# VectorE sums key tiles 6 and 7 of each softmax half, and the score maxima are dealt unevenly over the steps

**Profile.** The page is one execution under the profiler, slowest core; times in us unless marked ns, Lnnn a source line. Parts: engine busy times, 40 slices in busy tenths (PEclk is TensorE's granted clock), DMA queues, the critical chain, the costliest instruction groups (busy, mean ns, idle before and its releaser), DMA issues. The chain is left out here.

```text
span 1485.0 us, 24458 instructions
## 1 busy us (share of the span) xinstructions
PE 1437.2 (97%) x7600; PEld 888.9 (60%) x7600; DVE 972.9 (66%) x1593; ACT 797.5 (54%) x1448; POOL 930.7 (63%) x386
## 2 busy tenths in 40 slices
PE   6999999989999999999999999999999979999996
PEld 4887888854444554444445545544444358888885
DVE  5434434867776776776767767767664457888884
ACT  5323232125666676666766766766667734444442
POOL 0000000007878878878888788788788737888883
PEclk9999999999999999999999999999999989999998
DMA  7476544742404404414413422422400423443430
GB/s 272 163 200 252 179 174 156 198 144 51 97 29 108 108 19 107 109 33 92 117 39 80 114 56 64 115 66 53 115 10 21 140 69 104 127 136 119 136 103 37
DMA packets 116331, 160.07 MB, mean 108 GB/s; under 512 B 15237, under 2 KB 66053, under 8 KB 116229
## 3 DMA queue, kind: packets, MB, share of 16 engines
q1 hardware_dynamic: 116232, 158.79, 38.4%
HBM read 98.92 MB, written 59.24 MB: 107 GB/s over the span
## 5 line engine op out<-in xcount | busy, mean ns | idle before, releaser
L607 DVE TENSOR_REDUCE m_nmax<-m_pm 128x1 f32<-128x1024 f32 x512 | 602.8, 1218 | 235.7 <-PE m_pm L592 233.6
L883 ACT ACTIVATE a_probs<-a_s 128x512 f32<-128x512 f32 x960 | 524.0, 598 | 194.6 <-PE a_s L947 176.5
L861 POOL TENSOR_TENSOR a_acc_p<-a_acc_p,a_probs 128x2048 f32<-128x2048 f32 x124 | 571.4, 4608 | 12.4 <-ACT a_probs L883 1.0
L947 PE MATMUL a_s<-m_q,m_k 98*128 98x512 f32 x960 | 367.7, 424 | 6.4 <-DVE a_ones L936 4.3
L592 PE MATMUL m_pm<-m_k,m_q 96*128 96x512 f32 x1024 | 324.8, 399 | 3.1 <-DVE m_nmax L607 3.1
L947 PEld LDWEIGHTS a_s<-m_q,m_k 98*128 98x128 f32 x960 | 180.8, 189 | 241.9 <-ACT a_probs L883 178.5
L861 POOL TENSOR_TENSOR a_acc_p<-a_probs 128x2048 f32<-128x2048 f32 x32 | 146.7, 4584 | 220.5 <-ACT a_probs L883 220.5
L957 PE MATMUL a_o<-a_probs,a_vs 128*32 128x512 f32 x2048 | 273.6, 606 | 0.7 <-ACT a_probs L883 0.7
L592 PEld LDWEIGHTS m_pm<-m_k,m_q 96*128 96x128 f32 x1024 | 191.7, 190 | 44.2 <-DVE m_nmax L607 6.6
L241 POOL TENSOR_TENSOR q_rstd<-q_veps,q_mhalf 128x4 f32<-128x4 f32 x8 | 8.1, 1013 | 229.1 <-DVE q_veps L316 229.1
L77 PE MATMUL q_pp<-q_xT_hi,q_w_hi 128*128 128x512 f32 x256 | 103.8, 405 | 1.4 <-DVE q_xT_lo L324 1.4
(11 more groups left out here) (121 smaller groups left out, 1872.6 us busy)
## 6 DMA issues: line engine op xcount, KB each, us to landing
qk_hi<-q_o_hi SPq DMA_DIRECT2D x64, 256.0 KB, 2.3
qk_lo<-q_o_lo SPq DMA_DIRECT2D x64, 256.0 KB, 2.5
m_q<-qk_hi SPq DMA_DIRECT2D x32, 512.0 KB, 6.5
m_k<-qk_hi SPq DMA_DIRECT2D x32, 512.0 KB, 13.5
v_d<-q_o_v SPq DMA_DIRECT2D x32, 256.0 KB, 2.3
m_q<-qk_lo SPq DMA_DIRECT2D x16, 512.0 KB, 8.9
m_k<-qk_lo SPq DMA_DIRECT2D x16, 512.0 KB, 13.0
a_vs<-v_d SPq DMA_DIRECT2D x16, 512.0 KB, 15.0
```

The source lines that it names most:

```text
L607: self.nc.vector.tensor_reduce(self.nmax[:, r, m:m + 1], self.pm[:, m % 2], AX.X, ALU.max, negate=True).then_inc(self.taken[m % 2], 1)
L861: nc.gpsimd.tensor_tensor(acc_p[:, h], before, probs[:, (ESTEPS * r + s) % SLOTS], ALU.add).then_inc(padd_done, 1)
L883: nc.scalar.activation(probs[:, (ESTEPS * r + s) % SLOTS, h], score_bank(u, s, h), ACT.Exp, scale=SCALE).then_inc(s_taken, 1)
L947: nc.tensor.matmul(score_bank(u, s, h), mx.k[r][0:STACK, h, kt * P:(kt + 1) * P], mx.q[r][0:STACK, h, half * QH:(half + 1) * QH], start=Tr ...
```

**Timings so far.**

- median of 3 runs: 1486.08 us
- profiled execution, span: 1486.85 us, 1485.0 us
- busy PE / DVE / ACT / POOL: 1437.2 / 972.9 / 797.5 / 930.7 us
- DVE maxima, L607, x512: 602.8 us, 1218 ns each
- ACT exponentials, L883, x960: 524.0 us, 598 ns each
- PE column sums of tiles 6 and 7, L979, x480: 57.0 us, 592 ns each
- window 600 to 700 us: PE / DVE / ACT / POOL busy: 100.00 / 69.96 / 67.63 / 82.98 us

**Computes.**

```python
def attn(x):                                   # 16 heads of 32
    q, k, v = split(x @ Wq.T + bq), split(x @ Wk.T + bk), split(x @ Wv.T + bv)
    scores = einsum('bhqd,bhkd->bhqk', q, k) * 32 ** -0.5
    return merge(softmax(scores) @ v) @ Wo.T + bo

def ffn(x):                                    # 8 experts of rank 16, the best 2 of each token
    wmat = top2_gates(softmax(x @ gate_w.T)) * 16.0
    h = einsum('th,erh->etr', x, A) * wmat.T[:, :, None]
    return x @ W.T + einsum('etr,eor->to', h, B)

x = x + layernorm(attn(layernorm(x)))
x = x + layernorm(ffn(layernorm(x)))
```

**Change tried.** The tiles 6 and 7 of a half are added by VectorE into a new tile `acc_d`, one tensor_reduce for each head, in steps 8 to 11 of the unit (half 0) and 0 to 3 of the next (half 1). TensorE sums `acc_d` in place of the two tiles. The exponential that reuses a slot of tile 6 or 7 waits for the tensor_reduce of its head, in place of TensorE's sum. `SUM0` and `SUM1` move from steps 10 and 2 to 12 and 4. The maxima tiles per step go from two each to the list `MAXIMA`.

```diff
--- before.py
+++ after.py
@@ -467,7 +467,6 @@
 ESTEPS = 2 * KT
 RING = 3
 OPERAND = HG * S * 4
-MPER = 2
 LEAD = 4
 ROWS = ESTEPS - LEAD
 AHEAD = 1
@@ -476,10 +475,12 @@
 LOAD_AFTER = 2
 
 
-BY_PE, BY_PE_LAST = (6, 7), (3, 5, 6, 7)
-BY_POOL, BY_POOL_LAST = (tuple(kt for kt in range(KT) if kt not in d) for d in (BY_PE, BY_PE_LAST))
+BY_DVE, BY_PE_LAST = (6, 7), (3, 5, 6, 7)
+BY_POOL, BY_POOL_LAST = (tuple(kt for kt in range(KT) if kt not in d) for d in (BY_DVE, BY_PE_LAST))
+MAXIMA = (1, 2, 1, 2, 3, 2, 3, 2, 1, 2, 1, 2, 3, 3, 2, 2)
+assert sum(MAXIMA) == MSTEPS
 LAST = UNITS - 1
-SUM0, SUM1 = 10, 2
+SUM0, SUM1 = 12, 4
 SUSES = ESTEPS * HG + 2
 assert SUSES % SBANKS == 0
 
@@ -487,10 +488,10 @@
 def maxima_of(step, first):
 
     if step >= ESTEPS - LEAD:
-        return [(2, MPER * (step - ESTEPS + LEAD) + m) for m in range(MPER)]
+        return [(2, sum(MAXIMA[ROWS:step]) + m) for m in range(MAXIMA[step])]
     if first:
         return [(1, m) for m in range(MSTEPS) if m * ROWS // MSTEPS == step]
-    return [(1, MPER * (step + LEAD) + m) for m in range(MPER)]
+    return [(1, sum(MAXIMA[ROWS:]) + sum(MAXIMA[:step]) + m) for m in range(MAXIMA[step])]
 
 
 def score_use(u, s, h):
@@ -514,6 +515,11 @@
     tiles = BY_POOL_LAST if is_last(u) else BY_POOL
     before = 2 * u * (len(BY_POOL) - 1) + h * (len(tiles) - 1)
     return before + max(1, tiles.index(kt))
+
+
+def pair_summed(u, h, head):
+
+    return 2 * HG * u + HG * h + head + 1
 
 
 def summed_last(h, kt):
@@ -719,6 +725,7 @@
         ones = sb("a_ones", [P, DH])
         probs = sb("a_probs", [P, SLOTS, HG, QH])
         acc_p = sb("a_acc_p", [P, 2, HG, QH])
+        acc_d = sb("a_acc_d", [P, HG, QH])
         po_sb = sb("a_po_sb", [P, 2, QH])
         den = sb("a_den", [P, 2, QH])
         den_c = sb("a_den_c", [P, RC])
@@ -732,6 +739,7 @@
         pv_done = sem("a_pv_done")
         padd_done = sem("a_padd_done")
         tile_summed = sem("a_tile_summed")
+        dsum_done = sem("a_dsum_done")
         po_taken = sem("a_po_taken")
         o_out, den_out, rec_out = ffn.o_out, ffn.den_out, ffn.rec_out
         den_in = sem("a_den_in")
@@ -872,10 +880,11 @@
                 if exists(old_u):
                     if is_last(old_u) and old_kt in BY_PE_LAST:
                         act.wait_ge(tile_summed, summed_last(old_h, old_kt))
-                    elif not is_last(old_u) and old_kt in BY_PE:
-                        act.wait_ge(s_done, sum_use(old_u, old_h))
+                    elif not is_last(old_u) and old_kt in BY_DVE:
+                        return lambda head: act.wait_ge(dsum_done, pair_summed(old_u, old_h, head))
                     else:
                         act.wait_ge(padd_done, added(old_u, old_h, old_kt))
+                return lambda head: None
 
             def exponential(u, r, s, h):
                 use = score_use(u, s, h)
@@ -895,8 +904,9 @@
 
             def unit(u, r, turn):
                 for s in range(ESTEPS):
-                    slot_free(u, s)
+                    head_free = slot_free(u, s)
                     for h in range(HG):
+                        head_free(h)
                         exponential(u, r, s, h)
 
                         if h == 1 and s == 0 and exists(u - 1):
@@ -919,6 +929,19 @@
                 wait(dve, rec_out, DMA * u)
                 nc.vector.reciprocal(rec_c[:, :], den_c[:, :]).then_inc(rec_done, 1)
 
+            def sum_pair(u, r, h, head):
+
+                first = (ESTEPS * r + KT * h + BY_DVE[0]) % SLOTS
+                assert first + 1 < SLOTS
+                if head == 0:
+                    dve.wait_ge(s_taken, score_use(u, KT * h + BY_DVE[1], HG - 1))
+                    if h:
+                        dve.wait_ge(s_done, sum_use(u, 0))
+                    elif exists(u - 1):
+                        dve.wait_ge(s_done, sum_use(u - 1, 1))
+                nc.vector.tensor_reduce(acc_d[:, head], probs[:, first:first + 2, head].rearrange("p s q -> p q s"),
+                                        AX.X, ALU.add).then_inc(dsum_done, 1)
+
             def unit(u, r, turn):
                 for s in range(ESTEPS):
                     early, late = maxima_tiles(u, s)
@@ -926,6 +949,10 @@
                         mx.reduce_tile(dve, u + offset, (r + offset) % RING, m)
                     if s == ROWS and exists(u + 1):
                         mx.split_rows(dve, u + 1)
+                    if s < HG and exists(u - 1):
+                        sum_pair(u - 1, (r - 1) % RING, 1, s)
+                    if KT <= s < KT + HG and not is_last(u):
+                        sum_pair(u, r, 0, s - KT)
                     for offset, m in late:
                         mx.reduce_tile(dve, u + offset, (r + offset) % RING, m)
                     if s == SUM1 + 7 and exists(u - 1):
@@ -973,7 +1000,9 @@
                 pd = sum_bank(u, h)
                 if not is_last(u):
                     pe.wait_ge(s_taken, sum_use(u, h) - SBANKS)
-                alone = [] if is_last(u) else [probs[:, (ESTEPS * r + KT * h + kt) % SLOTS] for kt in BY_PE]
+                alone = [] if is_last(u) else [acc_d]
+                if not is_last(u):
+                    pe.wait_ge(dsum_done, pair_summed(u, h, HG - 1))
                 for n, tile in enumerate(alone):
                     for head in range(HG):
                         nc.tensor.matmul(pd[head * DH:(head + 1) * DH, :], ones[:, :], tile[:, head],
```

**Forecast.** TensorE was taken to set the pace, its losses and waits lengthening the kernel one for one: 1486 - 26 + 35 + 12 = 1507, and a little for the transposition, 1509 us; range 1495 to 1528, slower 0.88.

**Outcome.** Slower: a run takes 3.8% more time than it did.

The changed kernel takes 1543.1 us (median of four runs, 1541.89 to 1544.24) where the kernel before took 1486.36 us in the same runs: a ratio of 1.0378, with a 95% interval of 1.0365 to 1.0390. The direction is the one forecast; the size, 57 us, is more than twice the forecast 23 us and outside the range.

A forecast was written before the change was run, and what follows sets the result against it.

The forecast's parts named there:

- Removal of one of the two column sums: On TensorE, one column sum remains of two tiles summed alone: 0.86 us saved per half unit, 25.8 us over 30 halves.
- The three-tile steps: Steps with three maxima tiles: TensorE waits on VectorE for the first bank, losing 0.63 us at some 56 new places, 35 us.
- The rival in the prediction: Sums fit VectorE's gaps at thinned steps, triple steps lose nothing, the whole saving shows: 1460 us; faster was given 0.08.
- the one-tile steps: Steps with one maxima tile: no loss counted for them; a tile of two matmuls was taken as worth about 0.47 us.
- The late exponential: In steps with sums, the last exponential waits for VectorE's sum of its head: 0.4 us at 29 places, 12 us lost.
- the transposition: Transposition of the rows, now followed by two tiles: may cost a few us more, taking the sum from 1507 to 1509 us.

**Why the prediction had the direction right and the size wrong.**

**The main cause.** The kernel became slower mainly because of the uneven list of maxima tiles: put alone into the kernel before, with the sums left on TensorE, it took 1545.65 us against 1487.92. In a unit TensorE loses 4.1 us to it and gains 1.7 us from the column sums that it no longer makes. The list is not the whole of it: with the sums on VectorE and two tiles in every step the kernel still took 1515.36 us, since VectorE then falls behind in the steps with sums. Each part alone makes the kernel slower, and taking the list out of the changed kernel wins back 28 of its 57 us.

**Removal of one of the two column sums, 26 us: right.** It was forecast at 0.86 us a half unit on the path, and the timeline after shows one sum of 0.86 us where two took 1.72. The gain is there and is paid away elsewhere.

**The three-tile steps, 0.63 us each at 56 places, 35 us: right, with the cause named.** Two late tiles fill both PSUM banks, and the next early tile needs the first of them before VectorE's 1.2 us reduction is through. The steps measured 4.17 us after, as they had in the first unit before. With the reductions cut to half their length and TensorE's work left as it was, such a step fell to 3.64 us and the kernel with the list alone from 1545.65 to 1512.63 us; 4.4 us of this fall lie in unit 0, which has such steps without the list. The rival in the prediction, that VectorE would have caught up in the longer steps and the steps with three tiles would lose nothing, fell: with the list alone VectorE was idle for 0.71 us before the three tiles, and the step took 4.17 us all the same.

**What failed first: the one-tile steps were taken to give back a whole tile.** The sum counted no loss where a step has one maxima tile; it let each shrink by 0.47 us, from 3.07 to 2.60. They took 2.88 to 2.97 us. In such a step of the changed kernel (707.46 to 710.35 us) the weighted sum waits for the exponentials of heads 2 and 3: 0.53 us from the start of the score matmul to the first exponential, 1.14 us for two of them, 0.22 us to the weighted sum, and 1.00 us for that itself (707.46 to 708.46), which is 2.89. TensorE has too little work in between to cover this: the trace shows it idle for 0.20 us there, released by the exponentials. With VectorE's reductions half as long this wait stayed (0.17 us); no run made the exponentials shorter. The loss is 0.33 us on average at 56 places, 18 us, the largest term that the sum lacked. The row for it was on the page before: exponentials of 598 ns each, two back to back.

**What failed second: the last unit.** The prediction priced every unit alike. In the last one VectorE's queue holds the split of the feed-forward weights between the sums; TensorE waited 9.9 us there once, and directly after it, at a granted clock of 0.50, two column sums took 1.9 us each in place of 1.04. With the split moved behind the sums the clock stayed at 1.00 there and the kernel took 1531.76 us, 11 us less.

**The late exponential, 0.4 us at 29 places, 12 us: mechanism right, size too large.** The exponential that reuses a slot of key tile 6 or 7 now waits for VectorE's sum. With the uneven list this cost 0.14 to 0.16 us a time, about 4 us. With two tiles in every step it cost 1.27 us a time, so the list does what it is shaped for.

**A pause of ScalarE that no step foresaw.** In unit 13, the first behind the loop of units 1 to 12, ScalarE stood 7.5 us (1.8 before), and that unit grew by 6.5 us more than the others. All three kernels with the sums on VectorE had it (7.2 to 7.5 us); with the list alone, at either length of the reductions, it was 1.8 to 1.9 us. So it goes with the sums. They change the programs of ScalarE, VectorE and TensorE, and which of these it belongs to is not shown. In each of the six traces one 8 KB packet of the instruction queue q14 starts within this pause. Where the pause is short, the packet starts 0.3 us into it and is the only transfer; where it is long, the packet starts 5.1 to 5.4 us into it, and the loads of the next operands fill the DMA engines throughout. A wait for instructions behind these loads would fit this, but no run moved the one or the other, or undid the waits head by head alone, so the cause stays open.

Together, from the kernel after: -26 + 36 for the three-tile steps, + 18 for the one-tile steps, + 3 for the transposition (0.18 us in 14 units), + 4 for the late exponentials, + 11 for the last unit and what follows it (356.3 - 345.0 from the last transposition to the end), + 6.5 for ScalarE's pause: 53 us of the 55 us between the two profiled spans.

**What to carry to other kernels.**

When work in two banks is dealt unevenly, two tiles back to back make the next one wait for the consumer of the first: price the bunching from a stretch where it already happens, as the first unit showed here. Price the thinned steps too, by the next chain behind the bound (here score, two exponentials, weighted sum at 2.89 us), since a step can't shrink below it. And read the in-order queue of the engine that gets the work once for each special unit, first, last and behind a loop, because one long item in it delays everything that waits for the new work.

**What the hardware showed beyond what was expected.**

VectorE's sum reads the two key tiles in turn, 8 KB apart, and still takes 1245 ns for 1024 elements, against 1216 ns for the maximum over 1024 adjacent elements of PSUM. The Trainium skill, in "SBUF — State Buffer" under "Specifications (TRN2)", says that SBUF is read in 16-byte lines and that each crossing to a new line pays a penalty. By that these sums should be slow; no penalty of that kind is to be seen in these rows, and the measurement decides. The two rows differ in memory and operation, though; no run sums adjacent elements of SBUF for comparison.

GpSimd's additions took 4608 ns before and 4589 ns after, with 149 us of VectorE's sums new beside them. The Trainium skill, in the same page under "SBUF: two separate sides", says that VectorE holds the ports it shares with GpSimd only in a two-port mode or with two SBUF inputs. The sums have one input, and the trace agrees.

ScalarE's pause behind the loop, 7.2 to 7.5 us with the sums on VectorE and 1.8 to 1.9 us without, came with one 8 KB packet on the instruction queue q14 in all six traces, and ended 1.5 to 2.1 us after that packet started. Long pauses fell where operand loads filled the DMA engines, short ones where nothing else was moved. The Trainium skill, in "Runtime: NRT & Kernel Launch" under "Instruction fetch mechanics", says that instructions come in 16 KiB blocks through a queue of the engine's own, and that a taken branch to a place outside the blocks at hand stalls the engine until a fetch is done. The instruction queue q8 moved 58 packets with 0.95 MB before and 29 with 0.48 MB after, about 16 KB each, which agrees with the blocks; those of q14 are half as large (41 with 0.34 MB after), and there the measurement decides. That the pause is such a fetch is not shown by any run here.
